# Adding the two gated parts on the vector engine before one transpose, in place of summing two transposes in PSUM

## The chip, the cores and the metric

One Trainium2 chip; the program runs on all 8 of its cores, each on its own data, with no exchange between cores. The time is device microseconds of the slowest core, from one launch. The engines of a core are TensorE (PE in the rows, with its weight loads as PEld), the vector engine (DVE), ScalarE (ACT), GpSimd (POOL) and the queue of SyncE (SP), which here only issues transfers.

## The reference, cut to what matters

One transformer layer on x of 4 x 4096 x 1024. Both branches read the normalized input and are added to x:

```python
xn = _layernorm(x)
# attention branch: 16 heads of 64; window of 128 keys, and a remote part
local = _local_attention(heads(q), heads(k), heads(v))
remote = lat_out @ rout_w + rout_b            # 4 latent heads, 64 pooled chunks
gate = sigmoid(local @ gl_w + remote_h @ gr_w)
mixed = gate * local + (1.0 - gate) * remote_h
attn = mixed @ out_w + out_b
# feed-forward branch: ternary weights, 8-bit activations, inner width 4096
ffn = bitlinear(silu(bitlinear(xn, w_gate)) * bitlinear(xn, w_up), w_down)
x + attn + ffn
```

## The kernel before, in words

Core c takes half a sequence: 2048 tokens, which are 16 tiles of 128. The program is written engine by engine, each with its own instruction list in a fixed order, and semaphores between them; no scheduler moves anything. It has three stages with a barrier of all engines between them: the layer norm (`*_ln`), attention (`*_attn`), and the feed-forward part (`*_ffn`). The change is in attention.

In attention the loop runs t from 0 to 16. Round t does the scores, softmax and values of tile t ("now"), the q, k and v projections for the next tile ("nxt", absent in t = 15 and 16) and the gate, mixing and output projection of tile t - 1 ("prev", absent in t = 0). Only t = 1 to 14 have all three. Within a round, and in each engine's order:

- TensorE: scores of the first eight heads (L636 to L649), latent scores (L746, L750), two chunks of k (L605), transposes of the probabilities (L660), values (L670), a chunk of q, the scores of the other heads, then the transposes of the mixed tile (L791, L793), values, the transposes of the latent probabilities `lpb` (L802, L803), the second q chunk, the output projection (L817), the v chunks (L613), the remote part (L678), the latent q (L628, L620) and the gate column (L860).
- The vector engine evacuates nearly all of that from PSUM: row maxima (L923), k (L875), q (L885), the transposed probabilities `PT` (L931), v (L895), remote rows `rem` (L1002), the output rows (L995). It normalizes `lpb` (L1082, L1085, L1095) and works out the gate: `ga` is gate times the softmax's reciprocal sum, `gb` is 1 - gate (L1013 to L1042). Then L1062 writes m1 = AVs * ga in bf16 and L1070 m2 = rem * gb in bf16.
- ScalarE does the exponentials (L1161, L1191), copies the values `AVs` (L1172) and the transposed mix `mixT` (L1201) out of PSUM, and sums the absolute values of 96 weight slabs (L1151).

The mix is summed by TensorE: for each of 8 column blocks, m1's block is multiplied by the identity into PSUM (start) and m2's block is accumulated on it (stop). ScalarE copies the fp32 sum to bf16 as `mixT`, the stationary operand of L817. `AVs` is written for the next tile once `m1_done` says that L1062 has read it. TensorE waits for the transposes of half 0 on `k_evac` and of half 1 on `q_evac` too, since PSUM banks 6 and 7 are shared with the k and q chunks. In the trace both m1 and m2 bear the name m.

Of the kernel before, what the change touches and what calls it, by code (L numbers as in the profile page):

```python
# [10 lines left out]
BF16 = mybir.dt.bfloat16  # L11
# [6 lines left out]
D = 1024  # L18
S = 4096
B = 4  # L20
NH = 16
HD = 64
# [18 lines left out]
def build_nc():  # L41
# [46 lines left out]
    def NEXT(name, shape, dt):  # L88
        off = cursor[0]
        cursor[0] = (off + nbytes(shape, dt) + 31) // 32 * 32  # L90
        return AT(name, shape, dt, off)


    identb = NEXT("identb", [128, 128], BF16)
# [50 lines left out]
    ROLL1 = cursor[0]  # L145
    AVs = NEXT("AVs", [128, NH, 66], F32)
    rem = NEXT("rem", [128, D], F32)
    m1 = NEXT("m1", [128, D], BF16)
    m2 = NEXT("m2", [128, D], BF16)
    mixT = NEXT("mixT", [128, 8, 128], BF16)  # L150
    OB0 = cursor[0]
    obuf = NEXT("obuf", [128, 2, D], F32)
# [8 lines left out]
    ga = NEXT("ga", [128, NH], F32)  # L161
    gb = NEXT("gb", [128, NH], F32)
# [41 lines left out]
    pb = [psum[:, 512 * i:512 * i + 512] for i in range(8)]  # L204
# [365 lines left out]
    m1_done = sem("m1_done")  # L570
    m2_done = sem("m2_done")
    mt_mm = sem("mt_mm")
    mt_evac = sem("mt_evac")
# [26 lines left out]
    def pe_attn(e):  # L600
# [88 lines left out]
        for c in range(8):  # L689
            inst = e.transpose(bank[:, 64 * c:64 * c + 64],  # L690
                               pooled[0:64, 128 * c:128 * c + 128],
                               identb[0:64, 0:64])
# [38 lines left out]
        for t in range(NT + 1):  # L731
# [40 lines left out]
            if prev:  # L772

                e.wait_ge(m1_done, t)
                e.wait_ge(m2_done, t)
                for half in range(2):
                    if half == 0 and nxt:
                        e.wait_ge(k_evac, 2 * t + 6)
                    elif half == 0 and now:
                        e.wait_ge(lsub, t + 1)  # L780
                    elif half == 0:
                        e.wait_ge(r_evac, 2 * t)
                    elif nxt:
                        e.wait_ge(q_evac, 2 * t + 3)
                    else:
                        e.wait_ge(rq_evac, t + 2)
                    for c in range(4):
                        f = slice(512 * half + 128 * c,
                                  512 * half + 128 * c + 128)
                        dst = pb[6 + half][:, 128 * c:128 * c + 128]  # L790
                        e.matmul(dst, m1[:, f], identb[:, :],  # L791
                                 start=True, stop=False)
                        inst = e.matmul(dst, m2[:, f], identb[:, :],  # L793
                                        start=False, stop=True)
                    inst.then_inc(mt_mm, 1)
            if now:
                e.wait_ge(pt_evac, 4 * t + 2)
# [74 lines left out]
    def dve_attn(e):  # L872
# [103 lines left out]
        for pair in range(2):  # L976
            if pair:
# [8 lines left out]
                out=zt[:, :],  # L986
# [19 lines left out]
        for t in range(NT + 1):  # L1006
# [50 lines left out]
                k_copy(pb[7], 0, t + 2)  # L1057
            if prev:
                e.wait_ge(gstep, gs)
                if t >= 2:  # L1060
                    e.wait_ge(mt_mm, 2 * (t - 1))
                e.tensor_tensor(  # L1062
                    out=m1[:, :].rearrange("p (h d) -> p h d", h=NH),
                    in0=AVs[:, :, 0:64], in1=ga[:, :].unsqueeze(
                        2).broadcast_to([128, NH, HD]),
                    op=Alu.mult).then_inc(m1_done, 1)
            if now:
                pt_copy(t, 0)
            if prev:
                e.tensor_tensor(  # L1070
                    out=m2[:, :].rearrange("p (h d) -> p h d", h=NH),
                    in0=rem[:, :].rearrange("p (h d) -> p h d", h=NH),
                    in1=gb[:, :].unsqueeze(2).broadcast_to([128, NH, HD]),
                    op=Alu.mult).then_inc(m2_done, 1)
            if nxt:
                k_copy(pb[6], 1, t + 2)
                q_copy(pb[7], 0, t + 1)
# [70 lines left out]
    def act_attn(e):  # L1148
        def slab_sum(idx):
            e.wait_ge(ab_in[idx % 4], 16 * (idx // 4 + 1))  # L1150
            e.activation(out=slabA[:, idx % 4, :], in_=slabA[:, idx % 4, :],  # L1151
                         func=AFT.Abs,
                         accum_out=absS[:, idx:idx + 1]).then_inc(abs_done, 1)

        def exps(t, g):
            n = 4 * t + g
            e.wait_ge(mx_done, n + 1)
            if n >= 2:
                e.wait_ge(t_mm, n - 1)
            for i in range(4):  # L1160
                inst = e.activation(  # L1161
                    out=P[:, g % 2, i, :].rearrange("p (b j) -> p b j", b=2),
                    in_=s_view(g % 2)[:, i, :, :], func=AFT.Exp,
                    bias=smax[:, g % 2, i:i + 1], scale=1.0)
            inst.then_inc(ex_done, 1)

        def values_copy(t, g):
            e.wait_ge(a_mm, 4 * t + g + 1)
            if g == 0 and t >= 1:
                e.wait_ge(m1_done, t)  # L1170
            h0 = 8 * (g // 2) + g % 2
            e.copy(AVs[:, h0:h0 + 7:2, :],  # L1172
                   pb[5][:, 0:264].rearrange("p (i c) -> p i c", i=4)
                   ).then_inc(a_evac, 1)

        e.wait_ge(rvo_mm, 1)
        for b in range(4):
            inst = e.copy(RVO[:, b // 2, 512 * (b % 2):512 * (b % 2) + 512],
                          pb[b][:, :])
        inst.then_inc(rvo_ready, 1)  # L1180
        for t in range(NT + 1):
            now = t < NT
            prev = t >= 1
            if prev:
                e.wait_ge(z_gate, t)
                e.activation(out=et[:, :], in_=zt[:, :], func=AFT.Exp,
                             scale=-1.0).then_inc(e_gate, 1)
            if now:
                exps(t, 0)
                e.wait_ge(lsub, t + 1)  # L1190
                e.activation(out=lsf[:, :, :], in_=lsf[:, :, :],  # L1191
                             func=AFT.Exp).then_inc(lexp, 1)
                exps(t, 1)
                slab_sum(6 * t)
                values_copy(t, 0)
            if prev:
                for half in range(2):
                    e.wait_ge(mt_mm, 2 * t - 1 + half)
                    if half == 0 and t >= 2:
                        e.wait_ge(o_mm, 2 * (t - 1))  # L1200
                    e.copy(mixT[:, 4 * half:4 * half + 4, :].rearrange(  # L1201
                        "p a n -> p (a n)"),
                        pb[6 + half][:, :]).then_inc(mt_evac, 1)
            if now:
                values_copy(t, 1)
                exps(t, 2)
                exps(t, 3)
                slab_sum(6 * t + 1)
                slab_sum(6 * t + 2)
                slab_sum(6 * t + 3)  # L1210
                values_copy(t, 2)
                slab_sum(6 * t + 4)
                values_copy(t, 3)
                slab_sum(6 * t + 5)
# [461 lines left out]
```

## Time and profile before

| | |
|---|---|
| Time, median of 3 runs | 1453.6 us (1453.13 to 1455.05) |
| The profiled execution's own time | 1452.93 us |
| Its span on the slowest core (core 3) | 1451.4 us (cores: 1442.3 to 1451.4) |
| Mean granted TensorE clock, core 3 | 0.915 |
| Busy: PE, DVE, ACT, POOL | 81%, 50%, 42%, 8% |
| Attention's loop, L923's first start to L817's last | about 195 to 603 us |

The span runs from the first to the last instruction; the profiled time is 1.5 us more, and the median of the runs 0.7 us above that. Busy shares over the whole span mix three stages with different limits, so they say little of attention. An engine that waits shows as a gap, with the operation that ended it in brackets.

### The profile page before, as it was taken

The page shows a single profiled execution, that of the slowest core. Times are in us where ns is not written, and L with a number is a line of the kernel's source. Part 1 is how long each engine was busy: PE and PEld are TensorE (multiplying, and loading weights), DVE is VectorE, ACT ScalarE, POOL GpSimd, SP SyncE. Part 2 cuts the span into 40 slices and gives each one's busy share as a digit, 9 for nine tenths or more (in the row PEclk, how much of TensorE's full clock was granted, in tenths as well). Part 3 has the DMA queues.
Part 4 walks back from the last instruction along what each step waited for, and adds up shares of the span by engine and source line. Part 5 has one row for each costly group of instructions (what it writes and reads, how often), then busy time and mean ns, then how long its engine had stood idle before and what let it go on. Part 6 is the DMA issues. An engine that isn't in the chain of part 4 may idle for free.

```text
span 1451.4 us, 24543 instructions; the slowest of 8 cores (1442.3 to 1451.4 us)
## 1 busy us (share of the span) xinstructions
PE 1171.5 (81%) x9088; PEld 653.7 (45%) x9088; DVE 731.3 (50%) x1284; ACT 609.8 (42%) x913; POOL 119.0 (8%) x134
## 2 busy tenths in 40 slices
PE   0424689999999998436663499999999999999987
PEld 0212366767676765212221244444444444444443
DVE  4467567778787877334445433433333433333421
ACT  1657436666566665366668712222212222212300
POOL 1284000000000000000000000000000000000010
PEclk9755699999999999768887699999999999999998
DMA  9996506364545555296665501111101111100010
GB/s 203 210 231 185 172 16 204 132 210 141 197 154 174 178 160 191 96 338 232 229 227 222 176 1 37 37 37 37 37 1 37 37 37 37 37 1 30 30 58 30
DMA packets 47813, 174.11 MB, mean 120 GB/s; under 512 B 5584, under 2 KB 7888, under 8 KB 41552
## 3 DMA queue, kind: packets, MB, share of 16 engines
q1 hardware_dynamic: 36576, 145.27, 30.2%
q0 software_dynamic: 11120, 27.27, 7.8%
q8 instruction: 75, 1.23, 0.3%
q14 instruction: 42, 0.34, 0.1%
HBM read 162.03 MB, written 20.97 MB: 126 GB/s over the span
## 4 chain that ended last, share of the span: by engine, by line
PE 70%; DMA 7%; ACT 7%; issue 7%; DVE 7%; SPq 1%; DVEq 0%; ACTq 0%; POOLq 0%; POOL 0%; PEldq 0%; PEld 0%
PE psum L1456 14%; PE psum L1458 14%; PE psum L1469 8%; PE psum L1471 8%; PE psum L605 7%; ACT slab L1300 5%; DMA xb<-x_own 4%; PE psum L613 4%; PE psum L817 4%; PE psum L660 2%; PE psum L1443 2%; DMA slab<-wu_l 2%; PE psum L649 1%; PE psum L670 1%; PE psum L628 1%
## 5 line engine op out<-in xcount | busy, mean ns | idle before, releaser
L1456 PE MATMUL psum<-WG,XQ 128*128 128x512 fp8e4 x1024 | 399.3, 390 | 73.4 <-DVE H L1372 44.0
L1458 PE MATMUL psum<-WU,XQ 128*128 128x512 fp8e4 x1024 | 398.3, 389 | 0.0
L1309 ACT ACTIVATE sg_sb<-psum,gsc 128x512 f32<-128x512 f32 x128 | 86.9, 685 | 479.4 <-PE psum L1456 479.3
L1469 PE MATMUL psum<-WD,xh 128*128 128x512 fp8e4 x512 | 197.1, 385 | 6.4 <-DVE yb L1402 6.4
L1471 PE MATMUL psum<-WD,xh 128*128 128x512 fp8e4 x512 | 197.1, 385 | 0.0
L1372 DVE SCALAR_TENSOR_TENSOR H<-psum,usc,sg_sb 128x512 f32<-128x512 f32 x128 | 95.9, 749 | 193.3 <-ACT sg_sb L1309 193.3
L1456 PEld LDWEIGHTS psum<-WG,XQ 128*128 128x128 bf16 x1024 | 102.4, 100 | 201.3 <-issue 90.2
L1458 PEld LDWEIGHTS psum<-WU,XQ 128*128 128x128 bf16 x1024 | 102.2, 100 | 123.2 <-issue 11.3
L1361 DVE TENSOR_SCALAR xh<-psum 128x1024 bf16<-128x1024 f16 x64 | 41.3, 687 | 218.4 <-PE psum L1443 218.4
L605 PE MATMUL psum<-XN,Wqkv 128*128 128x128 bf16 x2112 | 132.5, 222 | 22.1 <-DVE lsf L1051 20.3
L605 PEld LDWEIGHTS psum<-XN,Wqkv 128*128 128x128 bf16 x2112 | 123.9, 100 | 25.5 <-issue 25.3
L1300 ACT ACTIVATE slab<-slab,wsc 128x2048 int16<-128x2048 f32 x48 | 118.6, 2553 | 26.9 <-DMA slab<-wg_l 23.9
L1161 ACT ACTIVATE P<-psum,smax 128x256 bf16<-128x256 f32 x256 | 99.0, 486 | 37.1 <-DVE smax L923 37.1
L1151 ACT ACTIVATE slabA<-slabA 128x1024 f32<-128x1024 f32 x96 | 102.3, 1089 | 0.9 <-DMA slabA<-wg_l 0.8
L1377 DVE TENSOR_REDUCE hmax<-H 128x1 f32<-128x512 f32 x128 | 87.8, 686 | 13.9 <-DVE H L1372 0.9
L1469 PEld LDWEIGHTS psum<-WD,xh 128*128 128x128 bf16 x512 | 50.8, 99 | 68.7 <-issue 10.2
L1471 PEld LDWEIGHTS psum<-WD,xh 128*128 128x128 bf16 x512 | 50.8, 99 | 61.9 <-issue 3.6
L923 DVE TENSOR_REDUCE smax<-psum 128x4 f32<-128x1024 f32 x64 | 76.6, 1219 | 3.7 <-PE psum L649 2.3
L1317 ACT ACTIVATE H<-H,sh_t 128x1024 f32<-128x1024 f32 x64 | 68.1, 1137 | 2.9 <-DVE sh_t L1393 2.9
L1443 PE MATMUL psum<-identh,H 128*128 128x128 f16 x512 | 35.1, 222 | 41.2 <-DVE WD L1352 39.5
L613 PE MATMUL psum<-Wqkv,XN 128*128 128x512 bf16 x272 | 63.9, 379 | 0.0
L817 PE MATMUL psum<-Wout,mixT 128*128 128x512 bf16 x256 | 59.2, 385 | 1.4 <-ACT mixT L1201 1.4
(160 smaller groups left out, 1313.5 us busy)
## 6 DMA issues: line engine op xcount, KB each, us to landing
slabA<-wg_l SPq DMA_DIRECT2D x32, 512.0 KB, 6.7
slabA<-wu_l SPq DMA_DIRECT2D x32, 512.0 KB, 7.2
slabA<-wd_l SPq DMA_DIRECT2D x32, 512.0 KB, 7.1
slab<-wg_l SPq DMA_DIRECT2D x16, 1024.0 KB, 6.9
slab<-wu_l SPq DMA_DIRECT2D x16, 1024.0 KB, 7.2
slab<-wd_l SPq DMA_DIRECT2D x16, 1024.0 KB, 7.2
xb<-x_own SPq DMA_DIRECT2D x16, 512.0 KB, 23.9
xb<-x_other SPq DMA_DIRECT2D x16, 512.0 KB, 7.1
```

The costliest lines, as they stand in the source:

```text
L605: inst = e.matmul(bank[:, 128 * oc:128 * oc + 128], Wqkv[:, kk, c0:c0 + 128], XN[:, j, kk, :], start=(kk == 0), stop=(kk == 7))
L613: inst = e.matmul(bank[:, :], XN[:, j, kk, :], Wqkv[:, kk, c0:c0 + 512], start=(kk == 0), stop=(kk == 7))
L817: inst = e.matmul(pb[7 - half][:, :], mixT[:, kk, :], Wout[:, kk, 512 * half:512 * half + 512], start=(kk == 0), stop=(kk == 7))
L1151: e.activation(out=slabA[:, idx % 4, :], in_=slabA[:, idx % 4, :], func=AFT.Abs, accum_out=absS[:, idx:idx + 1]).then_inc(abs_done, 1)
L1161: inst = e.activation(out=P[:, g % 2, i, :].rearrange("p (b j) -> p b j", b=2), in_=s_view(g % 2)[:, i, :, :], func=AFT.Exp, bias=smax[:, ...
L1300: e.activation(out=slab_ints(idx), in_=slab[:, idx % 4, :], func=AFT.Copy, scale=wsc[:, mat:mat + 1]).then_inc(slab_round, 1)
L1372: e.scalar_tensor_tensor(out=hp, in0=pb[2 + i % 2][:, :], scalar=usc[:, t:t + 1], in1=sg_sb[:, i % 2, :], op0=Alu.mult, op1=Alu.mult).then ...
L1377: e.reduce_max(hmax[:, 8 * t + nt:8 * t + nt + 1], hp, axis=AX.X, apply_absolute_value=True).then_inc(hmax_ready, 1)
L1456: gi = e.matmul(bg[:, :], XQ[:, t % 4, kk, :], WG[:, kk, sl], start=(kk == 0), stop=(kk == 7))
L1458: ui = e.matmul(bu[:, :], XQ[:, t % 4, kk, :], WU[:, kk, sl], start=(kk == 0), stop=(kk == 7))
L1469: e.matmul(pd[:, 0:512], xh[:, k % 2, kc, :], WD[:, kc, 0:512], start=(kc == 0), stop=(kc == 31))
L1471: inst = e.matmul(pd[:, 512:1024], xh[:, k % 2, kc, :], WD[:, kc, 512:1024], start=(kc == 0), stop=(kc == 31))
```

## The change

The vector engine now scales both parts in place in fp32: first rem by gb, where L1062 stood, then AVs by ga, where L1070 stood. It waits until both have landed, and a third instruction adds them into the bf16 tile m1, which now has two buffers. `m1_done`, which frees AVs for the next tile and lets TensorE transpose, comes from this third instruction. TensorE transposes the one tile: 8 instructions in place of 16, into PSUM as bf16. ScalarE copies 512 bf16 columns of a bank in place of 512 fp32 ones. The wait for the transposes that read the buffer earlier reaches back two rounds in place of one. The bytes of SBUF are the same.

```diff
-    m1 = NEXT("m1", [128, D], BF16)
-    m2 = NEXT("m2", [128, D], BF16)
+    m1 = NEXT("m1", [128, 2, D], BF16)
...
                 e.wait_ge(m1_done, t)
-                e.wait_ge(m2_done, t)
...
-                        dst = pb[6 + half][:, 128 * c:128 * c + 128]
-                        e.matmul(dst, m1[:, f], identb[:, :],
-                                 start=True, stop=False)
-                        inst = e.matmul(dst, m2[:, f], identb[:, :],
-                                        start=False, stop=True)
+                        dst = pb[6 + half].bitcast(BF16)[
+                            :, 128 * c:128 * c + 128]
+                        inst = e.transpose(dst, m1[:, t % 2, f], identb[:, :])
...
                 e.wait_ge(gstep, gs)
-                if t >= 2:
-                    e.wait_ge(mt_mm, 2 * (t - 1))
+                rem3 = rem[:, :].rearrange("p (h d) -> p h d", h=NH)
                 e.tensor_tensor(
-                    out=m1[:, :].rearrange("p (h d) -> p h d", h=NH),
-                    in0=AVs[:, :, 0:64], in1=ga[:, :].unsqueeze(
+                    out=rem3, in0=rem3, in1=gb[:, :].unsqueeze(
                         2).broadcast_to([128, NH, HD]),
-                    op=Alu.mult).then_inc(m1_done, 1)
+                    op=Alu.mult).then_inc(m2_done, 1)
             if now:
                 pt_copy(t, 0)
             if prev:
                 e.tensor_tensor(
-                    out=m2[:, :].rearrange("p (h d) -> p h d", h=NH),
-                    in0=rem[:, :].rearrange("p (h d) -> p h d", h=NH),
-                    in1=gb[:, :].unsqueeze(2).broadcast_to([128, NH, HD]),
+                    out=AVs[:, :, 0:64], in0=AVs[:, :, 0:64],
+                    in1=ga[:, :].unsqueeze(2).broadcast_to([128, NH, HD]),
                     op=Alu.mult).then_inc(m2_done, 1)
+                e.wait_ge(m2_done, 2 * t)
+                if t >= 3:
+                    e.wait_ge(mt_mm, 2 * (t - 2))
+                e.tensor_tensor(
+                    out=m1[:, t % 2, :].rearrange("p (h d) -> p h d", h=NH),
+                    in0=AVs[:, :, 0:64], in1=rem3,
+                    op=Alu.add).then_inc(m1_done, 1)
...
-                        pb[6 + half][:, :]).then_inc(mt_evac, 1)
+                        pb[6 + half].bitcast(BF16)[:, 0:512]
+                        ).then_inc(mt_evac, 1)
```

On the vector engine, in the middle of round 1, before (line numbers of the kernel before; m is m1 or m2; PT, k_fm and q_fm are evacuations of PSUM):

```order
L875 TENSOR_TENSOR k_fm<-psum,qkb 128x512
L1062 TENSOR_TENSOR m_90<-AVs,ga 128x1024
L931 COPY PT<-psum 128x1024
L1070 TENSOR_TENSOR m_91<-rem,gb 128x1024
L875 TENSOR_TENSOR k_fm<-psum,qkb 128x512
L885 SCALAR_TENSOR_TENSOR q_fm<-psum,qkb 128x512
L931 COPY PT<-psum 128x1024
L1082 TENSOR_REDUCE lr<-lsf 128x4
L1085 RECIPROCAL lm<-lr 128x4
L1095 TENSOR_TENSOR lpb<-lsf,lm 128x256
```

The same place of the changed kernel (its own line numbers):

```order
L871 TENSOR_TENSOR k_fm<-psum,qkb 128x512
L1057 TENSOR_TENSOR rem<-rem,gb 128x1024
L927 COPY PT<-psum 128x1024
L1064 TENSOR_TENSOR AVs<-AVs,ga 128x16x64
L1071 TENSOR_TENSOR m_90<-AVs,rem 128x1024
L871 TENSOR_TENSOR k_fm<-psum,qkb 128x512
L881 SCALAR_TENSOR_TENSOR q_fm<-psum,qkb 128x512
L927 COPY PT<-psum 128x1024
L1082 TENSOR_REDUCE lr<-lsf 128x4
L1085 RECIPROCAL lm<-lr 128x4
L1095 TENSOR_TENSOR lpb<-lsf,lm 128x256
```

One instruction of 128x1024 stands more there, ahead of the second k copy and all that follows it up to `lpb`.

On TensorE, in the same round, around the transposes of the mixed tile, before (16 rows of L791 and L793 in turn, of which the last two stand here) :

```order
L791 MATMUL psum<-identb,m_90 128x128
L793 MATMUL psum<-identb,m_91 128x128
L670 MATMUL psum<-vext,PT 128x66 x8
L802 MATMUL psum<-identb,lpb 128x128
L803 MATMUL psum<-identb,lpb 128x128
L605 MATMUL psum<-XN,Wqkv 128x128 x32
L817 MATMUL psum<-Wout,mixT 128x512 x16
```

And in the changed kernel, where L790 is the transpose of the mixed tile:

```order
L648 MATMUL psum<-k_fm,q_fm 128x128 x16
L790 MATMUL psum<-identb,m_90 128x128 x8
L669 MATMUL psum<-vext,PT 128x66 x8
L798 MATMUL psum<-identb,lpb 128x128
L799 MATMUL psum<-identb,lpb 128x128
L604 MATMUL psum<-XN,Wqkv 128x128 x32
L813 MATMUL psum<-Wout,mixT 128x512 x16
```

Sixteen instructions became eight; nothing else changed its place on TensorE.

## Rows read from the trace of the kernel before

**Rows 1.** The page: the span

```profile
span 1451.4 us, 24543 instructions; the slowest of 8 cores (1442.3 to 1451.4 us)
```

**Rows 2.** Windows of core 3: length, busy (instructions) by engine, granted clock, DMA

```profile
400.67:425.33 24.66, 23.57 (x315) 17.32 (x316) 19.21 (x37) 15.56 (x37) 0.53 (x1) 1.00 0.50 158
...
573.66:600.00 26.34, 16.77 (x145) 10.25 (x146) 15.65 (x27) 14.64 (x34) 0.53 (x1) 0.76 0.21 73
```

**Rows 3.** Timeline, vector engine, middle of a round: start, length, line, [idle before <- releaser]

```profile
400.10 0.42 DVE L1051 TENSOR_TENSOR lsf<-psum,lm 128x256 f32<-128x256 f32 x1
...
402.17 1.22 DVE L1062 TENSOR_TENSOR m<-AVs,ga 128x1024 bf16<-128x1024 f32 x1
...
403.30 0.69 DVE L931 COPY PT<-psum 128x1024 bf16<-128x1024 bf16 x1
403.90 1.22 DVE L1070 TENSOR_TENSOR m<-rem,gb 128x1024 bf16<-128x1024 f32 x1
...
405.03 0.69 DVE L875 TENSOR_TENSOR k_fm<-psum,qkb 128x512 bf16<-128x512 f32 x1
...
406.23 0.68 DVE L931 COPY PT<-psum 128x1024 bf16<-128x1024 bf16 x1
...
407.69 0.42 DVE L1095 TENSOR_TENSOR lpb<-lsf,lm 128x256 bf16<-128x256 f32 x1 [0.17 <-DVE lm L1085]
```

**Rows 4.** The same timeline, TensorE and ScalarE

```profile
400.67 1.95 PE L605 MATMUL psum<-XN,Wqkv 128*128 128x128 bf16 x32 [1.03 <-DVE lsf L1051]
...
405.69 0.38 ACT L1172 COPY AVs<-psum 128x264 f32<-128x264 f32 x1 [1.27 <-PE psum L670]
...
406.89 0.23 PE L791 MATMUL psum<-identb,m 128*128 128x128 bf16 x1
...
407.74 0.22 PE L793 MATMUL psum<-identb,m 128*128 128x128 bf16 x1
...
408.23 0.10 PEld L802 LDWEIGHTS psum<-identb,lpb 128*128 128x128 bf16 x1 [0.16 <-issue]
...
408.39 1.95 PE L605 MATMUL psum<-XN,Wqkv 128*128 128x128 bf16 x32
...
420.87 0.23 DVE L907 TENSOR_TENSOR vext<-psum,bvg 128x16 bf16<-128x16 f32 x1 [0.68 <-PE psum L860]
```

**Rows 5.** The chain of work, 396 to 426 us, at the same place: start, length, what

```profile
407.95 0.24 PE psum L670 x8
408.20 0.07 issue
```

**Rows 6.** Timeline, vector engine, before the first round: a 1024-element step and its reader

```profile
197.51 1.23 DVE L979 TENSOR_TENSOR obuf<-RVO,glgr 128x1024 f32<-128x1024 bf16 x1
198.84 1.22 DVE L985 TENSOR_REDUCE zt<-obuf 128x16 f32<-128x1024 f32 x1
```

**Rows 7.** Groups of 800 to 1400 us, vector engine: busy us, mean ns | idle before

```profile
L1402 DVE SCALAR_TENSOR_TENSOR yb<-psum,dsc_t,atl 128x1024 f32<-128x1024 f32 x13 | 16.6, 1275 | 0.0
```

**Rows 8.** Timeline, rounds 15 and 16

```profile
573.66 1.01 PE L660 MATMUL psum<-identb,P 128*128 128x128 bf16 x8 [2.98 <-ACT P L1161]
...
577.64 0.69 DVE L931 COPY PT<-psum 128x1024 bf16<-128x1024 bf16 x1 [0.30 <-PE psum L660]
...
580.63 2.35 DVE L923 TENSOR_REDUCE smax<-psum 128x4 f32<-128x1024 f32 x2 [1.09 <-PE psum L649]
...
582.44 3.61 PE L817 MATMUL psum<-Wout,mixT 128*128 128x512 bf16 x16 [0.57 <-ACT mixT L1201]
...
593.90 1.22 DVE L1070 TENSOR_TENSOR m<-rem,gb 128x1024 bf16<-128x1024 f32 x1
...
595.37 0.27 PE L791 MATMUL psum<-identb,m 128*128 128x128 bf16 x1 [5.35 <-DVE m L1070]
...
597.33 0.59 ACT L1201 CAST mixT<-psum 128x512 bf16<-128x512 f32 x1 [0.21 <-PE psum L793]
```

**Rows 9.** Timeline, TensorE, round 0

```profile
202.50 3.57 PE L605 MATMUL psum<-XN,Wqkv 128*128 128x128 bf16 x32 [4.91 <-DVE lsf L1051]
```

## The prediction

> **What bounds the kernel now.** I read the windows first, since the change touches one of three stages, and averages over the whole span of 1451.4 us [rows 1] hide what a stage waits for. In attention the rounds repeat: the last row of [rows 4] ends the wait that begins a new round on the vector engine, and a window from one second k chunk (L605) to the next gives 24.66 us for a round in the middle [rows 2]. TensorE is busy 23.57 us of that, the vector engine 19.21, ScalarE 15.56, at the full granted clock (1.00). So TensorE looks like the bound, with 78% for the vector engine.
>
> Next the timeline of one round. The reader is to see that the two engines take turns. The vector engine starts at 420.87 on TensorE's last word of the round (L860), as it did one round earlier, and then works with hardly a break while TensorE, after the first of the two k chunks, waits 1.03 us for it to read the latent scores (L1051), which free a PSUM bank for the second [rows 4]. From the end of L1051 (400.10 + 0.42 = 400.52) both run side by side to the transposes of `lpb`. The vector engine goes L923, L875, L1062, L931, L1070, L875, L885, L931, L1082, L1085, L1095, with starts that touch, and ends `lpb` at 407.69 + 0.42 = 408.11 [rows 3]. TensorE loads `lpb` as weights at 408.23, after an idle 0.16 us, and goes on to the second q chunk [rows 4]. From there to L860 TensorE leads, and the vector engine waits for it.
>
> This is the point of the case. The chain of work runs through TensorE here (values to 408.19, 0.07 us of "issue", then L802) [rows 5], so a reader of the chain alone would take the 16 transposes ahead of it for the cost. But 408.11 and 408.23 are 0.12 us apart, while L1051's end to the start of the k chunk that it released is 400.67 - 400.52 = 0.15 us [rows 3, 4]. So the vector engine's `lpb` arrives last or within 0.1 us of it. The two paths are in balance, and the change shortens one and lengthens the other: the longer one counts.
>
> **The change part by part.** *Vector engine, one operation more.* The two products keep their size. Output in fp32 in place of bf16: L979 writes 1024 fp32 in 1.23 us [rows 6], and L1062 writes 1024 bf16 in 1.22 [rows 3], so nothing. The add of two full fp32 streams isn't in this trace; the nearest rows are L1062 and L1070, 1.22 us each, and, from above, L1402, two full fp32 streams of 1024 with one in PSUM, at 1275 ns [rows 7]. I take 1.22, since this add reads SBUF alone as they do. Unhindered, the next instruction starts 1.13 us after such a one (403.90 to 405.03) [rows 3]. But the add waits for the two products to land: L985, which reads what the 1024-element L979 wrote, starts 0.10 us after its end (197.51 + 1.23 = 198.74, then 198.84) [rows 6], where an instruction without a wait starts 0.09 before (405.12 against 405.03). So products to k copy now take 1.22 + 0.10 + 1.13 = 2.45 us in place of 1.13: **1.32 us more per round**. From both sides: the gap could be 0.17 as before `lpb` [rows 3] and the add 1.275, 1.32 + 0.07 + 0.05 = 1.44; below, if the add needed no gap, 1.13. A gain from it is excluded: the engine does all it did and one thing more.
>
> *TensorE, eight instructions fewer.* The 16 start from 406.89 to 407.74 [rows 4], 0.057 us apart, so 8 fewer free 8 x 0.057 = 0.45 us. But they stand ahead of the wait for `lpb`, which is now later, so the gain is only a longer wait.
>
> *What waits.* In the round of [rows 3, 4] with 1.32 added: the add ends at 403.90 + 1.32 + 1.22 = 406.44, the second k copy at 405.03 + 1.32 + 0.69 = 407.04; TensorE comes to the transposes at 406.89 and waits some 0.3 us for it. Half 1 waits for the q copy between, and the values for the second `PT` copy, 406.23 + 1.32 + 0.68 = 408.23. `lpb` is done at 409.43, and TensorE loads it at about 409.55 in place of 408.23. Nothing later gives this back: TensorE's order is fixed, and the vector engine's waits in the second half (as the 0.68 us in [rows 4]) are for TensorE, which is late by the same. The whole round moves by 1.32.
>
> *ScalarE.* It copies the first `AVs` at 405.69 and now has to wait for the add, 406.44: some 0.9 us late [rows 4]. The values of group 1 need this copy, but wait until 408.3 for `PT`. So it costs nothing; without that cover it would be up to 0.9 us a round. The copy of `mixT` keeps its 512 elements.
>
> *The second buffer of m1* takes away a wait on transposes done a round ago; nothing.
>
> *The sum.* Rounds 1 to 14 have this shape: 14 x 1.32 = 18.5 us. In round 15 there are no k and q copies, and the vector engine waits 0.30 us for transposes and 1.09 for scores behind the two products [rows 8]. That is 1.39, more than 1.32, so the extra is hidden; and since L817 waits 0.57 us for `mixT` there [rows 8], fewer transposes may start it, and ScalarE's exponentials, perhaps 0.2 us earlier: -0.2. In round 16 TensorE waits 5.35 us for the second product [rows 8]. That comes 1.32 later; the two copies of `mixT`, of which the second began at 597.33, can then follow each other 0.5 apart from about 597.3: they end some 0.5 us later than before. Together 18.5 - 0.2 + 0.5 = **18.8 us**. The stages around are separated by barriers and move whole. On the profiled execution's own time, 1452.9 + 18.8 = 1471.7; the median of the runs is 0.7 above that execution, which gives **1472.4 us**, 1.3% slower. The bounds per round give 14 x 1.13 + 0.3 = 16.1 and 14 x 1.44 + 0.3 = 20.5, so 1469.7 to 1474.1.
>
> **The rivals.** *TensorE is the bound, as the chain says, and the vector engine has room (faster).* It idles 24.66 - 19.21 = 5.45 us a round [rows 2], more than the 1.32. Then only the shorter transposes count: 14 x 0.45 = 6.3 and about 0.5 at the slow end, 1453.6 - 6.8 = 1446.8. For it: the chain, and 96% busy. Against it: the idle time lies behind `lpb`; between L1051 and `lpb` the starts of [rows 3] touch but for the waits on its own results, of 0.17 us and less. It decides if `lpb` could come 1.3 us later without TensorE noticing; it was there 0.12 us before its use. Chance 0.05.
>
> *Part of it is absorbed.* Some wait in the second half is longer than TensorE needs. If half of 1.32 were given back, 14 x 0.66 + 0.3 = 9.5: 1463. Chance 0.06, with no row for it. Full absorption, no change, gets 0.02.
>
> *The clock falls.* After an idle 4.91 us in round 0, 32 matmuls took 3.57 us where 1.95 is usual [rows 9, 4], which is 1.2 GHz in place of 2.4; after 2.98 us at the start of round 15 eight transposes took 1.01 [rows 8], and that window has a granted clock of 0.76 [rows 2]. The new waits are 0.3, 0.4, 0.4 and 0.85 us, about 1.9 in sum, between 406.9 and 409.6 us of that round. Each round with such a fall would lose the 1.6 us of one k chunk at least: 14 x 1.6 = 22 more, 1495. Against it: the present 1.03 us never did it in 14 rounds. Chance 0.05. A rule bears on this: the page "TensorE: Matmul & The Clock Gate" (section "Part 4: PE-mode transpose") says that transposes don't count as busy to the gate in the way matmuls do, and gives about 275 ns for one. By that the edit, which puts 8 of them where 16 plain matmuls stood, would make a fall likelier and bring the 1495; no run here yet shows an effect of them on the clock.
>
> *ScalarE's late copy counts.* If the late `AVs` pushes the `mixT` copies or the exponentials: 14 x 0.9 = 12.6 more, 1485. ScalarE is busy 15.56 of 24.66 us and slack follows. Chance 0.03. The add may also read its two SBUF streams one after the other, 1.07 us more: 1487. Chance 0.02.
>
> **How the numbers follow.** The forecast has 0.77, and its own range is 1469 to 1475. Below it lie 0.13, above it 0.10. The range for 8 in 10 is 1465 to 1479: it has the forecast with a margin for the bounds and for what the later stages vary, and the edges of the absorbed case. Faster by over 0.2% (about 3 us, what a measurement of this kernel can tell from no change): 0.05; within 0.2%: 0.02; slower: 0.93.
>
> **What would show it.** Rounds of 26.0 us from second k chunk to second k chunk, and a third 1024-element operation of 1.22 to 1.28 us ahead of the second k copy, 0.1 us after the product. TensorE idle 0.7 to 0.9 us before `lpb`'s weights, put down to L1095, and small waits before the transposes and values. ScalarE's first `AVs` copy released by the add. Round 15 no longer than before. I am wrong if the rounds stay near 24.7 or shrink to 24.2 (the vector engine had room), if granted clock is under 1.00 in rounds 2 to 14, or if the add takes twice its time.

## The result, and the profile after

| | before | after |
|---|---|---|
| median, us | 1453.68 (4 runs, 1453.13 to 1455.05) | 1487.03 (4 runs, 1486.78 to 1490.21) |
| span, core 3, us | 1451.4 | 1485.5 |
| spans of the cores, us | 1442.3 to 1451.4 | 1468.2 to 1485.5 |
| granted clock, core 3 | 0.915 | 0.906 |

The ratio is 1.0233, 95% interval 1.0215 to 1.0251: 33.3 us slower, where 18.8 were forecast. In a few executions of the kernels that follow, and of the kernel before beside them, the cores of one die or of both had a lower granted clock and took longer; all medians and ratios in this document leave them out.

The page of the changed kernel, its span, the granted clock in 40 slices and the chain by engine:

```profile
span 1485.5 us, 24302 instructions; the slowest of 8 cores (1468.2 to 1485.5 us)
...
PEclk9755799999999999857888599999999999999998
...
PE 62%; DVE 13%; issue 8%; DMA 8%; ACT 7%; SPq 1%; DVEq 0%; ACTq 0%; POOLq 0%; POOL 0%; PEldq 0%; PEld 0%
```

The clock string tells nothing here, as it rounds a slice of 37 us. The chain does: before, the vector engine had 7% of it and now it has 13%. The timeline of a round, further down, shows where: it now leads in the round's middle.

The three large steps on the vector engine, from the groups of 200 to 620 us (busy us, mean ns | idle before):

```profile
L1071 DVE TENSOR_TENSOR m<-AVs,rem 128x1024 bf16<-128x1024 f32 x15 | 18.4, 1226 | 2.5 <-DVE AVs L1064 2.2
L1064 DVE TENSOR_TENSOR AVs<-AVs,ga 128x1024 f32<-128x1024 f32 x15 | 18.3, 1218 | 0.0
L1057 DVE TENSOR_TENSOR rem<-rem,gb 128x1024 f32<-128x1024 f32 x15 | 18.2, 1216 | 0.0
```

Each takes what was forecast: 1226 ns for the add, and fp32 outputs in place cost nothing (1216 and 1218 ns). Only the idle time ahead of the add, 2.5 us in 15 or 0.17 each, is more than the 0.10 taken.

One round in which the clock held, from the timeline of all engines. It answers to [rows 3, 4], but is one of the rounds that are 0.35 us longer than the others:

```profile
417.92 1.95 PE L604 MATMUL psum<-XN,Wqkv 128*128 128x128 bf16 x32 [1.03 <-DVE lsf L1047]
...
419.42 1.21 DVE L1057 TENSOR_TENSOR rem<-rem,gb 128x1024 f32<-128x1024 f32 x1
...
421.15 1.22 DVE L1064 TENSOR_TENSOR AVs<-AVs,ga 128x1024 f32<-128x1024 f32 x1
...
422.54 1.23 DVE L1071 TENSOR_TENSOR m<-AVs,rem 128x1024 bf16<-128x1024 f32 x1 [0.17 <-DVE AVs L1064]
...
423.68 0.68 DVE L871 TENSOR_TENSOR k_fm<-psum,qkb 128x512 bf16<-128x512 f32 x1
423.85 0.38 ACT L1172 COPY AVs<-psum 128x264 f32<-128x264 f32 x1 [2.19 <-DVE m L1071]
...
424.51 0.38 PE L790 MATMUL psum<-identb,m 128*128 128x128 bf16 x4 [0.31 <-DVE k_fm L871]
...
425.11 0.38 PE L790 MATMUL psum<-identb,m 128*128 128x128 bf16 x4 [0.21 <-DVE q_fm L881]
...
425.81 0.40 PE L669 MATMUL psum<-vext,PT 128*128 128x66 bf16 x8 [0.32 <-DVE PT L927]
...
426.69 0.43 DVE L1095 TENSOR_TENSOR lpb<-lsf,lm 128x256 bf16<-128x256 f32 x1 [0.53 <-DVE lm L1085]
...
427.26 0.22 PE L798 MATMUL psum<-identb,lpb 128*128 128x128 bf16 x1 [1.05 <-DVE lpb L1095]
...
427.39 1.95 PE L604 MATMUL psum<-XN,Wqkv 128*128 128x128 bf16 x32
...
429.17 3.62 PE L813 MATMUL psum<-Wout,mixT 128*128 128x512 bf16 x16
```

Every wait that was forecast is there: 0.31 us for the k copy (0.3 forecast), then 0.21 for the q copy (0.4), 0.32 for `PT` (0.4), and 1.05 for `lpb` (0.7 to 0.9). The last is 0.70 in most rounds; here the vector engine starts `lpb` 0.53 us after the reciprocal and not 0.17. ScalarE's first `AVs` copy is released by the add (L1071) and nobody waits for it. The second q chunk takes 1.95 us, as before.

Now another round of the same core, in which the k copy is awaited for 0.60 us and the rest as usual. TensorE alone:

```profile
336.81 1.95 PE L604 MATMUL psum<-XN,Wqkv 128*128 128x128 bf16 x32
...
341.47 0.38 PE L790 MATMUL psum<-identb,m 128*128 128x128 bf16 x4 [0.60 <-DVE k_fm L871]
...
343.87 0.22 PE L798 MATMUL psum<-identb,lpb 128*128 128x128 bf16 x1 [0.70 <-DVE lpb L1095]
...
343.99 3.06 PE L604 MATMUL psum<-XN,Wqkv 128*128 128x128 bf16 x32
346.85 4.19 PE L813 MATMUL psum<-Wout,mixT 128*128 128x512 bf16 x16
```

The first chunk takes 1.95 us; the one behind the wait for `lpb` takes 3.06 and the output projection 4.19 in place of 3.62. That is the clock at 1.2 GHz for a while. The windows around a round of each kind follow; the granted clock is the number behind the last bracket, 0.94 and 1.00. The second window ends 0.24 us before the next second k chunk starts, so that round takes 26.42 us:

```profile
334.60:362.60 28.00, 25.13 (x308) 18.14 (x309) 20.62 (x38) 15.80 (x37) 0.53 (x1) 0.94 0.52 170
417.92:444.10 26.18, 23.50 (x307) 16.89 (x307) 20.20 (x37) 15.62 (x36) 0.53 (x1) 1.00 0.47 139
```

From one latent subtraction (L1047) to the next, each of 8 cores has 14 rounds that answer to rounds 1 to 14. In the changed kernel a round takes 26.07 us, or 26.4 in two or three fixed places; 51 of the 112 take about 1.63 us more, and in all but one of them the second q chunk is the slow one. Before, one of 112 was long by as much, on core 1, and it began behind a single wait of 2.19 us. Below, "falls" are the rounds over 1.2 us longer than the second shortest of their core, at a granted clock of 0.95 or less. Core 3 has 7 of them; the others 3 to 8. Each count is of one execution, so small differences between two counts say little.

### The profile page after: what moved, and what is told of

It reads as the page before. It is cut to its first block, busy times and chain, and to the rows that moved or that the text cites. A ratio compares the mean times of both kernels' runs of the same rounds, so it can differ in the third digit from the quotient of the medians.

```text
span 1485.5 us, 24302 instructions; the slowest of 8 cores (1468.2 to 1485.5 us)
## 1 busy us (share of the span) xinstructions
PE 1182.6 (80%) x8960; PEld 657.4 (44%) x8960; DVE 750.4 (51%) x1300; ACT 612.5 (41%) x913; POOL 119.1 (8%) x134
## 3 DMA queue, kind: packets, MB, share of 16 engines
q8 instruction: 74, 1.21, 0.3%
## 4 chain that ended last, share of the span: by engine, by line
PE 62%; DVE 13%; issue 8%; DMA 8%; ACT 7%; SPq 1%; DVEq 0%; ACTq 0%; POOLq 0%; POOL 0%; PEldq 0%; PEld 0%
PE psum L1457 14%; PE psum L1459 13%; PE psum L1470 8%; PE psum L1472 8%; DMA xb<-x_own 4%; ACT slab L1301 4%; PE psum L612 4%; PE psum L604 4%; PE psum L813 4%; PE psum L1444 2%; DVE smax L919 1%; DVE PT L927 1%; DMA slab<-wu_l 1%; PE psum L659 1%; DVE k_fm L871 1%
## 5 line engine op out<-in xcount | busy, mean ns | idle before, releaser
L604 PE MATMUL psum<-XN,Wqkv 128*128 128x128 bf16 x2112 | 142.3, 231 | 21.8 <-DVE lsf L1047 20.0
L604 PEld LDWEIGHTS psum<-XN,Wqkv 128*128 128x128 bf16 x2112 | 133.4, 104 | 25.3 <-issue 25.1
L919 DVE TENSOR_REDUCE smax<-psum 128x4 f32<-128x1024 f32 x64 | 76.6, 1218 | 1.5
```

The source lines that it names most:

```text
L604: inst = e.matmul(bank[:, 128 * oc:128 * oc + 128], Wqkv[:, kk, c0:c0 + 128], XN[:, j, kk, :], start=(kk == 0), stop=(kk == 7))
L919: e.tensor_reduce(out=smax[:, g % 2, :], in_=s_view(g % 2), axis=AX.XY, op=Alu.max, negate=True).then_inc(mx_done, 1)
```

## Experiments

The question after the result is what of the change makes the clock fall: that transposes replaced matmuls, that TensorE has less to do, that it waits longer, or the new buffers. The ratios (95% interval) are against the kernel before on the same chip. The medians come from several chips, so kernels are better compared by their ratios.

| kernel | ratio | median, us | median round, us | falls of 112 |
|---|---|---|---|---|
| before | | 1453.7 | 24.67 | 1 |
| changed | 1.0233 (1.0215 to 1.0251) | 1487.0 | 26.43 | 51 |
| changed, plain matmuls | 1.0213 (1.0177 to 1.0249) | 1485.6 | 26.38 | 47 |
| before + one add | 1.0107 (1.0083 to 1.0131) | 1471.9 | 26.00 | 0 |
| before, 8 matmuls for 16 | 0.9986 (0.9971 to 1.0001) | 1452.0 | 24.67 | 1 |
| before + add, 8 for 16 | 1.0172 (1.0153 to 1.0191) | 1478.8 | 26.16 | 41 |
| changed, 14 idle matmuls | 1.0141 (1.0115 to 1.0168) | 1476.1 | 26.07 | 0 |
| changed, 4 idle matmuls | 1.0143 (1.0121 to 1.0165) | 1475.7 | 26.07 | 3 |
| changed, transposed twice | 1.0144 (1.0122 to 1.0166) | 1476.0 | 26.07 | 6 |
| changed, lpb later | 1.0092 (1.0073 to 1.0112) | 1467.6 | 25.49 | 0 |
| before, lpb later | 1.0010 (0.9999 to 1.0021) | 1456.2 | 24.77 | 0 |
| before, two moves | 0.9957 (0.9939 to 0.9975) | 1448.8 | 24.27 | 0 |
| before, four moves | 0.9973 (0.9961 to 0.9985) | 1450.2 | 24.31 | 0 |
| changed, four moves | 1.0071 (1.0046 to 1.0096) | 1462.8 | 25.20 | 0 |

The kernel with plain matmuls has one more long round, and the one with two moves three, in which TensorE stood still for 1.6 to 2.8 us put down to "issue", at a granted clock of 1.00; these are not counted, and what they wait for isn't shown.

**Plain matmuls.**

```diff
-                        dst = pb[6 + half].bitcast(BF16)[
-                            :, 128 * c:128 * c + 128]
-                        inst = e.transpose(dst, m1[:, t % 2, f], identb[:, :])
+                        dst = pb[6 + half][:, 128 * c:128 * c + 128]
+                        inst = e.matmul(dst, m1[:, t % 2, f], identb[:, :],
+                                        start=True, stop=True)
...
-                        pb[6 + half].bitcast(BF16)[:, 0:512]
-                        ).then_inc(mt_evac, 1)
+                        pb[6 + half][:, :]).then_inc(mt_evac, 1)
```

> The changed kernel, with the 8 transposes of the mixed tile as plain matmuls with the identity into fp32 PSUM, and ScalarE's copy of fp32 again. Theory (idle): TensorE's clock falls to 1.2 GHz because of the new waits ahead of lpb's transposes, whatever kind of instruction stands between them: falls in about half of rounds 1 to 14, time 1487 (1484 to 1490) as the changed kernel. Rival (transpose mode): the transposes count less as activity than matmuls; then no falls, rounds of 26.07 us, and 1453.7 + 14 x 1.40 + 1 = 1474.

47 falls and 1.0213, against 51 and 1.0233. The kind of instruction is not the cause. The page "TensorE: Matmul & The Clock Gate" of the Trainium skill (section "Part 4: PE-mode transpose") says that a transpose doesn't count as busy in the way a matmul does. This case shows no such difference, 47 falls of 112 rounds against 51; the measurement decides.

**One more add, TensorE as before.**

```diff
+    dum = NEXT("dum", [128, D], BF16)
...
                     op=Alu.mult).then_inc(m2_done, 1)
+                e.wait_ge(m2_done, t)
+                e.tensor_tensor(out=dum[:, :], in0=rem[:, :],
+                                in1=routb[:, :], op=Alu.add)
```

> The kernel before, with one more fp32 add of 1024 elements on the vector engine, behind the second product and a wait for it, into a tile that nobody reads; TensorE keeps its 16 matmuls. Theory (idle): the same 1.4 us later lpb, but TensorE has 0.45 us more work in the waits, so fewer rounds fall: 1474 to 1480, rounds of 26.07 us where the clock holds. Rival (the delay alone sets the fall): as many falls as in the changed kernel, 1485 to 1488. Rival (the change has another cost than the add): rounds well under 26.0 us, under 1470.

No fall in 112 rounds, and a round of 26.00 us; some falls and 1474 to 1480 us were expected. A round of core 3, TensorE and the vector engine:

```profile
430.07 1.21 DVE L1071 TENSOR_TENSOR m<-rem,gb 128x1024 bf16<-128x1024 f32 x1
...
431.39 1.23 DVE L1077 TENSOR_TENSOR dum<-rem,routb 128x1024 bf16<-128x1024 f32 x1
...
432.53 0.68 DVE L876 TENSOR_TENSOR k_fm<-psum,qkb 128x512 bf16<-128x512 f32 x1
...
433.36 0.22 PE L792 MATMUL psum<-identb,m 128*128 128x128 bf16 x1 [0.23 <-DVE k_fm L876]
...
435.76 0.22 PE L803 MATMUL psum<-identb,lpb 128*128 128x128 bf16 x1 [0.70 <-DVE lpb L1099]
```

The add starts 0.11 us after the product's end (430.07 + 1.21), and the k copy starts 2.46 us after the product where it was 1.13 before: 1.33 more, against the forecast's 1.32. Rounds 1 to 14 take 18.7 us more on core 3, against the 18.5 of the forecast. The ratio, 1.0107, is 16 us, with an interval of 12 to 19 that holds the forecast's sum of 18.8. So the delay alone costs a round what I had worked out. Besides the 1.03 us for the latent scores, TensorE waits 0.23 and 0.70 us in such a round, and its clock holds.

**8 matmuls in place of 16.** The output lacks the remote part.

```diff
-                        e.matmul(dst, m1[:, f], identb[:, :],
-                                 start=True, stop=False)
-                        inst = e.matmul(dst, m2[:, f], identb[:, :],
-                                        start=False, stop=True)
+                        inst = e.matmul(dst, m1[:, f], identb[:, :],
+                                        start=True, stop=True)
```

> The kernel before, with the second product left out of the mix on TensorE (8 plain matmuls for 16), the vector engine unchanged: the output lacks the remote part. Theory: lpb from the vector engine bounds this point, so the round stays at 24.6 to 24.67 us, at 1.00 of the clock: 1451 to 1454. Rival (TensorE is the bound, as the chain of work shows it): 14 x 0.45 us less, 1447. Rival (fewer instructions on TensorE lower its clock): falls in some rounds, 1458 or more.

A round of 24.67 us as before, one fall as before, and 0.9986 (0.9971 to 1.0001). Half of the sum's instructions are worth nothing by themselves in the rounds: `lpb` from the vector engine bounds this point, not TensorE, whatever the chain of work shows. TensorE now waits 0.51 us for `lpb` in a round.

**Both edits together.**

> The kernel before with both of the two earlier edits: one more fp32 add on the vector engine, and the second product left out of TensorE's sum (8 plain matmuls; the output lacks the remote part). Products go to bf16 tiles, AVs is released by the first product. Each edit alone had no falls of the clock. Theory (the delay and the missing 8 instructions together tip the clock, and nothing else of the change): falls in some 4 to 8 of rounds 1 to 14, 1480 to 1487. Rival (the in-place products or the late release of AVs are needed too): rounds of 25.99, no falls, 1471.

41 of 112 rounds fall, with a ratio of 1.0172 and a median of 1478.8 us, just under the 1480 to 1487 expected. One falling round of core 0:

```profile
361.93 0.22 PE L801 MATMUL psum<-identb,lpb 128*128 128x128 bf16 x1 [0.70 <-DVE lpb L1097]
...
362.06 3.39 PE L606 MATMUL psum<-XN,Wqkv 128*128 128x128 bf16 x32
365.25 3.85 PE L816 MATMUL psum<-Wout,mixT 128*128 128x512 bf16 x16
```

Neither edit alone gives more than the one fall that the kernel before has, and the two together do. The products in place, the bf16 PSUM tile and the later release of `AVs` are not needed for it. By the ratios it is still 9 us faster than the changed kernel, of which rounds 1 to 14 of the median core hold 3 (374.6 against 377.4); where the rest comes from is open.

**Idle matmuls in the wait.**

```diff
+                if prev:
+                    for _ in range(14):
+                        e.matmul(pb[4][:, 384:512], identb[:, :],
+                                 identb[:, :], start=True, stop=True)
                 e.wait_ge(lnorm, t + 1)
```

> The changed kernel, with 14 idle matmuls of 128 columns (identity by identity, into an unused part of bank 4) on TensorE just ahead of the wait for lpb, in rounds 1 to 15: about 0.8 us of work in a wait of 1.05 us. They add no time where lpb is late by more. Theory (idle): the granted clock stays at 1.00, all rounds take 26.07 us, and the time is 1453.7 + 14 x 1.40 + 1 = 1474 (1472 to 1477). Rival (the falls come from something else in the round, as the whole round's share of work or the transposes): falls as before, 1485 to 1488.

The round of 428 us on core 3, TensorE:

```profile
434.99 0.38 PE L790 MATMUL psum<-identb,m 128*128 128x128 bf16 x4 [0.31 <-DVE k_fm L875]
435.58 0.38 PE L790 MATMUL psum<-identb,m 128*128 128x128 bf16 x4 [0.21 <-DVE q_fm L885]
436.29 0.40 PE L669 MATMUL psum<-vext,PT 128*128 128x66 bf16 x8 [0.32 <-DVE PT L931]
436.52 0.94 PE L798 MATMUL psum<-identb 128*128 128x128 bf16 x14
437.38 0.22 PE L802 MATMUL psum<-identb,lpb 128*128 128x128 bf16 x1
...
437.51 1.95 PE L604 MATMUL psum<-XN,Wqkv 128*128 128x128 bf16 x32
```

The same waits for the k, q and `PT` copies stand here as in the changed kernel; only the one for `lpb` is filled. No falls, and 1.0141. Work that computes nothing makes the changed kernel 11 us faster by the medians (1487.0 against 1476.1) and 13 by the ratios.

**Four of them.** The same with `range(4)`.

> The changed kernel with 4 idle matmuls of 128 columns ahead of the wait for lpb in place of 14: about 0.2 us of work a round in place of 0.8. Theory (the clock follows how much TensorE works around the waits, gradually): fewer falls than the changed kernel's 4 to 9 of 14 and more than none, 1476 to 1484. Rival (a first instruction ahead of the wait is enough, as it cuts the wait up): none, 1474 to 1476. Rival (0.2 us is too little): as the changed kernel, 1485 to 1488.

Three falls and 1.0143. Some 0.2 us of work a round does nearly all that 0.8 us does; the gradual fall in between that I expected isn't there. All three falls are in round 5, where TensorE waits 0.60 us for the k copy in place of 0.31.

**Each transpose issued twice.**

```diff
-                        inst = e.transpose(dst, m1[:, t % 2, f], identb[:, :])
+                        for _ in range(2):
+                            inst = e.transpose(dst, m1[:, t % 2, f],
+                                               identb[:, :])
```

> The changed kernel, with each of the 8 transposes of the mixed tile issued twice in a row to the same place, so that TensorE has 16 instructions there as before, in transpose mode. Theory (the missing work of 8 instructions tips the clock): no falls or one or two, rounds of 26.07 us, 1474 (1472 to 1478). Rival (the products in place, the bf16 PSUM tile or the later release of AVs do it, since the kernel before with one more add had none of them): falls as in the changed kernel, 1485 to 1488.

Six falls and 1.0144. Here the wait for `lpb` is 0.70 us as in the changed kernel, and those for the q and `PT` copies are filled. So it is the missing work, not its place or kind: 8 instructions back where 8 were taken away. It also speaks against the rival of the run before, that the wait for `lpb` has to be cut up.

**`lpb` later.** TensorE needs `lpb` for the remote part only, well behind the second q chunk.

```diff
-                e.wait_ge(lnorm, t + 1)
-                bank = pb[4].bitcast(BF16)
-                e.transpose(bank[:, 0:128], lpb[:, 0:128], identb[:, :])
-                e.transpose(bank[:, 128:256], lpb[:, 128:256],
-                            identb[:, :]).then_inc(lt_mm, 1)
...
                 qk_chunk(pb[6], 0, 1, t + 2).then_inc(q_mm, 1)
+            if now:
+                e.wait_ge(lnorm, t + 1)
+                bank = pb[4].bitcast(BF16)
+                e.transpose(bank[:, 0:128], lpb[:, 0:128], identb[:, :])
+                e.transpose(bank[:, 128:256], lpb[:, 128:256],
+                            identb[:, :]).then_inc(lt_mm, 1)
```

> The changed kernel, with TensorE's two transposes of lpb moved behind the second q chunk. If the wait for lpb is where the delay reaches the round, TensorE goes on from the values at about 426.2 in place of 427.4 in the round around 420 us, so rounds of 24.9 us, no falls, 1453.7 + 14 x 0.26 + 1 = 1458 (1455 to 1463). Rival (the delay reaches TensorE elsewhere too, by PT or the k and q copies): rounds over 25.5, 1466 or more.

The falls are gone and 0.58 us of the round, but 24.9 was forecast and 25.49 came; the time, 1467.6, is the rival's. The wait moved. TensorE on core 3:

```profile
413.21 0.22 PE L805 MATMUL psum<-identb,lpb 128*128 128x128 bf16 x1
...
415.70 1.89 PE L814 MATMUL psum<-Wout,mixT 128*128 128x512 bf16 x8 [0.49 <-DVE q_fm L882]
```

The second half of the output projection waits 0.49 us for the second q copy, which the vector engine does behind its row maxima and the `lpT` copy. The delay reaches TensorE a second time, through another bank.

**The same move on the kernel before.**

> The kernel before with the same move. The wait that it takes away is 0.16 us a round: rounds of 24.5, 14 x 0.16 = 2.2 us less, 1451.4 (1449 to 1454), which these rounds may not tell from none. Rival (lpT, which comes later, holds up the remote part): rounds over 24.67, 1455 or more.

24.77 us a round, slower by 0.10: the forecast missed. The ratio, 1.0010 (0.9999 to 1.0021), can't be told from none. The 0.16 us of `lpb` went, and this came in its place, on core 3:

```profile
401.99 1.95 PE L605 MATMUL psum<-XN,Wqkv 128*128 128x128 bf16 x32 [0.19 <-ACT mixT L1202]
```

The second q chunk goes to the bank of the mix's first half, and ScalarE's copy of that isn't done earlier. So the later transposes gain nothing, and the round pays a little for the order; through which wait the last 0.1 us comes, these rows don't show.

**Latent steps earlier.** On the vector engine the latent maximum and subtraction go ahead of the gate's four small steps, which frees bank 6 sooner; with the move above.

> The kernel before with that move, and with the vector engine's two latent steps (maximum and subtraction) ahead of the gate's four small steps in place of behind them. The latter frees bank 6 some 0.8 us earlier, for which TensorE waits 1.03 us a round. With lpb off TensorE's way the whole 0.8 should count: rounds of 23.7, 14 x 0.95 = 13 us less, 1440 (1436 to 1446). Rival (the vector engine's chain up to PT bounds the round, and only the place of the wait moves): 24.4 or more, 1450 or more.

Two waits of TensorE on core 3:

```profile
445.18 1.95 PE L605 MATMUL psum<-XN,Wqkv 128*128 128x128 bf16 x32 [0.23 <-DVE lsf L1038]
...
453.20 1.95 PE L605 MATMUL psum<-XN,Wqkv 128*128 128x128 bf16 x32 [0.19 <-ACT mixT L1203]
```

The wait at the latent scores fell from 1.03 to 0.23 us, but the round gave only 0.40 of it: 24.27, not 23.7. Part came back ahead of the second q chunk, as 0.19 us for ScalarE's copy of `mixT`, and 0.14 for the second k copy. Still it is faster than both kernels, 0.9957 (0.9939 to 0.9975), 6 us.

**Two more moves on the vector engine.** The first k copy goes ahead of the second row maximum, and the second q copy between the last two.

```diff
+            if nxt:
+                k_copy(pb[7], 0, t + 2)
             if now:
                 row_max(t, 1)
-            if nxt:
-                k_copy(pb[7], 0, t + 2)
...
                 row_max(t, 2)
+                if nxt:
+                    q_copy(pb[6], 1, t + 1)
                 row_max(t, 3)
```

> The kernel before with the two moves of the last version (lpb's transposes behind the second q chunk; latent steps ahead of the gate's) and two more on the vector engine: the first k copy ahead of the second row maximum, and the second q copy between the last two row maxima. In the version with two moves TensorE waited some 0.3 us for the first k copy ahead of the q chunk; that should go: rounds of 24.0, 4 us under that version, 1444 (1441 to 1448). Rival (the later row maximum delays the exponentials that TensorE's second transposes wait for): rounds of 24.3 or more, 1448 or more.

24.31 us and 0.9973: no gain over the two moves, and the forecast of 24.0 missed; the rival's 24.3 came. TensorE on core 3:

```profile
401.53 0.61 PE L660 MATMUL psum<-identb,P 128*128 128x128 bf16 x8 [0.18 <-DVE PT L932]
...
405.23 1.95 PE L605 MATMUL psum<-XN,Wqkv 128*128 128x128 bf16 x32 [0.19 <-ACT mixT L1203]
```

It waits 0.18 us for the first `PT` copy, which now stands behind the moved k copy and the row maximum, and 0.19 again for `mixT`. The wait has moved once more.

The same moves on the changed kernel:

> The changed kernel with the same moves. Its vector engine has the add more ahead of the k, q and PT copies that TensorE waits for, so the latent steps' earlier end only makes these waits longer, and the vector engine's work from L903 to the PT copy bounds the round: rounds of 24.9 to 25.5, 1458 to 1467, slower than the kernel before. Rival (with the waits loosened the add lies in the vector engine's idle time and the shorter transposes count): rounds of 24.2 or less, 1447 or less.

25.20 us, within what was expected, and no falls. The transposes of the mix wait 0.77 us for the second k copy, behind the add:

```profile
405.08 0.38 PE L790 MATMUL psum<-identb,m 128*128 128x128 bf16 x4 [0.77 <-DVE k_fm L872]
```

With all the moves the changed kernel is still 0.7% slower than the kernel before, and 1.0% slower than that kernel with the same moves: the add is not hidden.

## Why the prediction was wrong

*The bound of the round: right.* Vector engine and TensorE in balance at `lpb`, the chain of work misleading. The kernel with 8 matmuls for 16 shows it (24.67 us).

*The cost of the add, 1.32 us a round: right for the delay by itself* (26.00 us with one more add), a little low in the changed kernel: 26.07, as its add waits 0.17 us for both products and takes 1226 ns. Over 14 rounds the changed kernel without falls (that with 14 idle matmuls) has 366.0 us against 346.2, that is 19.8 for the 18.5 in the sum.

*The waits, ScalarE's late copy: right.* 0.31 us for the k copy where 0.3 was said, 0.70 for `lpb` in most rounds where 0.7 to 0.9 was said, and the copy of `AVs` covered. The rivals at 1485 and 1487 (that copy, or an add of twice the time) have the measured number by chance: neither happened.

*The step that failed* is the one on TensorE: "So 8 fewer free 8 x 0.057 = 0.45 us. But they stand ahead of the wait for `lpb`, which is now later, so the gain is only a longer wait." The longer wait was priced at nothing. With the add and those 8 instructions in place no round of 112 fell; with the add and without them 41 to 51 did. And the rival that had this price, the falling clock, got 0.05 on the argument that "the present 1.03 us never did it in 14 rounds". That compared one wait with one wait, and on core 3 alone: on core 1 one round did fall. The changed round has five, of 1.03, 0.31, 0.21, 0.32 and 0.70 us, and less work among them. What the prediction had named as a sign that it is wrong, a granted clock under 1.00 in rounds 2 to 14, came: 0.94 in the window above. The rival's place, 1.2 GHz, and the 1.6 us a fall were right (1.63); only that about half of the rounds fall, not all, made it 1487 and not 1495.

*The sum against the span of core 3, which was the slowest before and after.* 14 rounds took 377.4 us for 346.2, 31.2 more: 19.8 for the delay and 7 falls for the other 11.4, 1.63 each. From the last latent subtraction to the last output copy, rounds 15 and 16, 603.87 to 636.57 against 572.92 to 603.81, there are 1.8 us more where 0.3 were forecast: in round 16 TensorE idled longer (7.21 us for 5.35), and the output projection took 6.08 us for 4.96 at the low clock. But the median of this stretch over the 8 cores is 31.8 us in both kernels, so what core 3 shows of it isn't shown to be the change's. Core 3, changed:

```profile
628.47 1.07 ACT L1201 COPY mixT<-psum 128x512 bf16<-128x512 bf16 x2 [5.84 <-PE psum L790]
...
629.69 6.08 PE L813 MATMUL psum<-Wout,mixT 128*128 128x512 bf16 x16 [0.94 <-ACT mixT L1201]
```

The remaining 1.1 of the 34.1 us lie outside attention's rounds; the spans of the cores differ by more than that from run to run, and I leave it open.

*The time is that of the slowest core.* Falls range from 3 to 8 a core. The slowest is core 3 with 7, 14 x 1.41 + 7 x 1.63 = 31.2 in its rounds; the three cores with 8 ended 1 to 3 us ahead of it, as they had begun round 1 earlier by 3.5 to 5.6 us. The core with 3 falls is the fastest, 1468.2 us.

*What stays open.* Which rounds fall. Rounds 3 and 4 of core 3 have the same five waits to 0.01 us, and the clock fell in the first and held in the second. Nor do the runs tell which of the waits count, as the added work changed more than one at a time. Nor was it tried whether less than 0.2 us of work would do.

## What to carry to other kernels

Removing work from an engine that waits is not free when that engine's clock depends on its work: price the idle time that is left behind, all the waits of a round and not the largest alone. With one more add and with the whole change the largest wait is the same 1.03 us; the waits of a round sum to 1.95 and to 2.57, and 0 and 51 rounds fall. Where two engines are in balance, the chain of work names one of them; compare the arrival of the awaited result with its use, and test by halving the work of the other. A few idle instructions in a wait are a cheap test of whether a slowdown is a delay or a clock: they gave back 11 to 13 of 33 us here, and told which was which.

## What the runs showed of the hardware

The granted clock of TensorE fell to 1.2 GHz in rounds in which it was still busy some nine tenths of the time (25.13 of 28.00 us), and with no single wait over 1.03 us in the round shown; before, it had fallen only behind waits of 2.19 (core 1), 2.98 and 4.91 us [rows 8, 9]. With one add more, it hung on 8 instructions of 0.057 us in a round of 26: 0 falls with them, 41 without. In the round of the changed kernel shown above the vector engine started `lpb` 0.53 us after the reciprocal that it reads, where 0.17 is usual [rows 3]; some 0.35 us more stands in two or three rounds, the same ones on every core, of most of these kernels, and its cause stays open.
